# Two layers of attention and a mixture of experts: where layer 1's last four tiles add their rows

## What was changed

The constant LAST is 4. Tiles 0 to 42 add as before, even ones to `acc[0]` and odd ones to `acc[1]`. Tiles 43 to 46 all add to `acc[1]`, and tiles 44 to 46 each wait until the add of the tile just before them has landed. `acc[0]` is complete when tile 42 has landed; SyncE then loads it, into space of `feat`, and VectorE, behind its last gate step, multiplies it by the modulation row and adds it to x, in four pieces. When all adds have landed and these four pieces are done, SyncE loads `acc[1]`, and VectorE multiplies it and adds it to x. The addition of the two fields to each other is gone. Layer 0 does the same work as before.

```diff
--- before.py
+++ after.py
@@ -55,6 +55,7 @@
 UNROLL = 4
 STEADY = 7
 LAG = 7
+LAST = 4
 
 TILES = [[16 * len(range(r, n, 4)) for r in range(4)] for n in SLOTS_T]
 TILES_BEFORE = [[16 * sum(len(range(r, n, 4)) for n in SLOTS_T[:l]) for r in range(4)] for l in range(3)]
@@ -213,6 +214,7 @@
 
 
         acc_in = ptm[:, 0:2 * NT * D].rearrange("p (a t c) -> p a t c", a=2, t=NT)
+        acc_early = feat_flat[:, 0:NT * D].rearrange("p (t c) -> p t c", t=NT)
 
         ident = consts[:, 0:P]
         iota_e = consts[:, P:P + 16]
@@ -505,6 +507,13 @@
                                   mod_dram[l][:, :].rearrange("b c -> (b c)").unsqueeze(0).broadcast_to([P, B * 4 * D])
                                   ).then_inc(ld_modbc, 16)
 
+            def load_sums(a, dst):
+
+                for m in range(NT // 2):
+                    nc.sync.dma_start(dst[:, 2 * m:2 * m + 2, :],
+                                      acc[a][2 * m * P:(2 * m + 2) * P, :].rearrange("(t p) c -> p t c", p=P)
+                                      ).then_inc(sums_loaded[m], 16)
+
             for l in range(2):
                 spread_unit(sp, nc.sync, l, 0, (0,), spread[0])
                 spread_unit(sp, nc.sync, l, 1, (0,), spread[1])
@@ -557,16 +566,16 @@
                         sp.wait_ge(y_sb[0], i + 1)
                         nc.sync.dma_start(results[i * P:(i + 1) * P, :], yt[:, i % 4, :]).then_inc(y_kept[i % 4], 16)
                     continue
+                for r in (0, 2):
+                    sp.wait_ge(y_summed[r], 16 * len(range(r, n - LAST, 4)))
+                load_sums(0, acc_early)
                 sp.wait_ge(y_ps[1], n)
-                for a in ((n - 2) % 2, (n - 1) % 2):
-                    for r in (a, a + 2):
-                        sp.wait_ge(y_summed[r], TILES[1][r])
-                    for m in range(NT // 2):
-                        nc.sync.dma_start(acc_in[:, a, 2 * m:2 * m + 2, :],
-                                          acc[a][2 * m * P:(2 * m + 2) * P, :].rearrange("(t p) c -> p t c", p=P)
-                                          ).then_inc(sums_loaded[m], 16)
+                for r in range(4):
+                    sp.wait_ge(y_summed[r], TILES[1][r])
+                sp.wait_ge(x_new[1], NT // 2)
+                load_sums(1, acc_in[:, 1, :, :])
             for m in range(NT // 2):
-                sp.wait_ge(x_new[1], m + 1)
+                sp.wait_ge(x_new[1], NT // 2 + m + 1)
                 nc.sync.dma_start(out[2 * m * P:(2 * m + 2) * P, :].rearrange("(t p) c -> p t c", p=P),
                                   x[:, 2 * m:2 * m + 2, :]).then_inc(stored, 16)
             sp.wait_ge(stored, 16 * (NT // 2))
@@ -644,10 +653,12 @@
                 def add_rows(i):
 
                     pool.wait_ge(y_sb[l], i + 1)
-                    if i >= 2:
-                        pool.wait_ge(y_summed[(i - 2) % 4], 16 * ((i - 2) // 4) + 16)
+                    tail = i >= SLOTS_T[1] - LAST
+                    before = i - 1 if i > SLOTS_T[1] - LAST else i - 2
+                    if before >= 0:
+                        pool.wait_ge(y_summed[before % 4], 16 * (before // 4) + 16)
                     nc.gpsimd.indirect_dma_start(
-                        out=acc[i % 2][:, :], out_offset=bass.IndirectOffsetOnAxis(ap=token[:, i:i + 1], axis=0),
+                        out=acc[1 if tail else i % 2][:, :], out_offset=bass.IndirectOffsetOnAxis(ap=token[:, i:i + 1], axis=0),
                         in_=yt[:, i % 4, :], in_offset=None, compute_op=ALU.add).then_inc(y_summed[i % 4], 16)
 
                 pool.wait_ge(zeroed, 16 * (2 + l + 1))
@@ -922,25 +933,30 @@
                     modulation_columns(0)
                 dve.wait_ge(xhat_ready[l], (b + 1) * TB)
 
-            def combine(l, b):
+            def combine(b):
 
                 for m in (2 * b, 2 * b + 1):
                     rng = slice(2 * m, 2 * m + 2)
-                    dve.wait_ge((acc_loaded, sums_loaded)[l][m], 64 if l == 0 else 32)
-                    if l == 0:
-                        for t in (2 * m, 2 * m + 1):
-                            count(nc.vector.tensor_scalar(acc_in[:, 0, t, :], acc_in[:, 0, t, :], gate[:, t, 0:1], None, ALU.mult))
-                        settle()
-                        for t in (2 * m, 2 * m + 1):
-                            count(nc.vector.scalar_tensor_tensor(acc_in[:, 0, t, :], acc_in[:, 1, t, :], gate[:, t, 1:2],
-                                                                 acc_in[:, 0, t, :], ALU.mult, ALU.add))
-                        settle()
-                    else:
-                        link(nc.vector.tensor_tensor(acc_in[:, 0, rng, :], acc_in[:, 0, rng, :], acc_in[:, 1, rng, :], ALU.add))
+                    dve.wait_ge(acc_loaded[m], 64)
+                    for t in (2 * m, 2 * m + 1):
+                        count(nc.vector.tensor_scalar(acc_in[:, 0, t, :], acc_in[:, 0, t, :], gate[:, t, 0:1], None, ALU.mult))
+                    settle()
+                    for t in (2 * m, 2 * m + 1):
+                        count(nc.vector.scalar_tensor_tensor(acc_in[:, 0, t, :], acc_in[:, 1, t, :], gate[:, t, 1:2],
+                                                             acc_in[:, 0, t, :], ALU.mult, ALU.add))
+                    settle()
                     link(nc.vector.tensor_tensor(acc_in[:, 0, rng, :], acc_in[:, 0, rng, :],
                                                  modbc[:, b, 3, :].unsqueeze(1).broadcast_to([P, 2, D]), ALU.mult))
-                    nc.vector.tensor_tensor(x[:, rng, :], x[:, rng, :], acc_in[:, 0, rng, :], ALU.add).then_inc(x_new[l], 1)
-                    dve.wait_ge(x_new[l], m + 1)
+                    nc.vector.tensor_tensor(x[:, rng, :], x[:, rng, :], acc_in[:, 0, rng, :], ALU.add).then_inc(x_new[0], 1)
+                    dve.wait_ge(x_new[0], m + 1)
+
+            def add_sums(m, src, landed):
+
+                rng = slice(2 * m, 2 * m + 2)
+                dve.wait_ge(sums_loaded[m], 16 * landed)
+                link(nc.vector.tensor_tensor(src[:, rng, :], src[:, rng, :],
+                                             modbc[:, m // 2, 3, :].unsqueeze(1).broadcast_to([P, 2, D]), ALU.mult))
+                return nc.vector.tensor_tensor(x[:, rng, :], x[:, rng, :], src[:, rng, :], ALU.add)
 
             for l in range(2):
                 if l == 0:
@@ -975,7 +991,7 @@
                 for n in range(EARLY):
                     split_fill(n)
                 if l == 1:
-                    combine(0, 1)
+                    combine(1)
                     normalise(1, 0, 1)
 
 
@@ -1322,11 +1338,15 @@
                 for s in range(SLOTS_T[l], SLOTS_T[l] + 3):
                     dve_step(0, s)
 
-                combine(l, 0)
                 if l == 0:
+                    combine(0)
                     normalise(1, 0, 0)
                 else:
-                    combine(1, 1)
+                    for m in range(NT // 2):
+                        add_sums(m, acc_early, 1).then_inc(x_new[1], 1)
+                    dve.wait_ge(x_new[1], NT // 2)
+                    for m in range(NT // 2):
+                        add_sums(m, acc_in[:, 1, :, :], 2).then_inc(x_new[1], 1)
 
 
         @block.tensor
```

## What the kernel has to compute

```python
def ffn(h):                                  # layer 1, over all 1,024 tokens
    t = h * rsqrt(mean(h * h) + EPS) * norm_w
    vals, idx = top_k(t @ gate_w.T + gate_b, 4)
    G = zeros((M, 16)).at[arange(M)[:, None], idx].set(softmax(vals))
    u = einsum('mh,eoh->emo', t, w1) + b1[:, None, :]
    a = minimum(u[..., ::2], LIMIT)
    b = clip(u[..., 1::2], -LIMIT, LIMIT)
    y = einsum('emi,edi->emd', a * sigmoid(ALPHA * a) * (b + 1.0), w2) + b2[:, None, :]
    return h + einsum('me,emd->md', G, y)

h = layernorm(x) * (1 + ca) + sa
x = x + ga * attention(h)
h = layernorm(x) * (1 + cb) + sb
x = x + gb * ffn(h)
```

## The kernel as it stood

| | us |
|---|---|
| median of three runs | 639.69 |
| lowest and highest | 639.0, 643.16 |
| profiled execution, its own time | 646.13 |
| profiled execution, span | 644.3 |
| PE busy | 508.8 |
| DVE busy | 355.6 |
| POOL busy | 224.3 |
| indirect adds (L649), 47 | 74.4 on GpSimd, 1583 ns each |

### Its profile

How to read it: one execution, slowest core, us unless ns; L and a number is a source line. 1 busy time by engine, 2 the same in 40 slices (tenths; PEclk the granted TensorE clock), 3 DMA queues, 4 the chain that set the end, 5 groups by cost and what they waited for, 6 DMA issues and landing times.

```text
span 644.3 us, 9619 instructions
## 1 busy us (share of the span) xinstructions
PE 508.8 (79%) x3124; PEld 331.4 (51%) x3124; DVE 355.6 (55%) x831; ACT 241.6 (37%) x530; POOL 224.3 (35%) x232
## 2 busy tenths in 40 slices
PE   4978879997759990648889899633699999999960
PEld 3444445555549980335455555433466666666640
DVE  3549676634654333395868555484654444444425
ACT  1425446643013330211555565313244444444430
POOL 2213022001044406322303121100367777777650
PEclk9989799989569995577989898955799999999995
DMA  8688053094113323189615812583134444444436
GB/s 291 89 99 106 6 124 44 13 356 191 49 53 122 124 82 90 49 108 153 89 11 81 282 37 100 147 347 114 50 57 77 82 82 74 81 77 80 66 44 200
DMA packets 37456, 69.67 MB, mean 108 GB/s; under 512 B 6916, under 2 KB 30164, under 8 KB 36520
## 3 DMA queue, kind: packets, MB, share of 16 engines
q0 software_dynamic: 14496, 31.08, 26.8%
q1 hardware_dynamic: 22632, 38.00, 19.8%
q10 hardware_dynamic: 288, 0.05, 0.0%
HBM read 38.93 MB, written 14.96 MB: 84 GB/s over the span
## 4 chain that ended last, share of the span: by engine, by line
PE 62%; DVE 13%; DMA 13%; issue 4%; ACT 3%; POOL 3%; SPq 0%; POOLq 0%; DVEq 0%; ACTq 0%
PE bank L1630 15%; PE bank L1651 9%; PE bank L1495 6%; PE bank L1465 5%; PE bank L1445 4%; DVE mx L1045 3%; DMA big<-mT 3%; PE bank L1421 3%; PE bank L1612 3%; DMA token_rows<-ptm 2%; PE bank L1383 2%; DMA big<-parts 2%; PE bank L1639 2%; PE bank L1627 2%; PE bank L1598 2%
## 5 line engine op out<-in xcount | busy, mean ns | idle before, releaser
L1045 DVE TENSOR_REDUCE mx<-bank 128x4 f32<-128x512 f32 (+2 forms) x96 | 97.8, 1041 | 41.0 <-PE bank L1448 40.5
L766 ACT ACTIVATE ptm<-bank 128x512 f32<-128x512 f32 x160 | 92.4, 597 | 63.5 <-PE bank L1468 60.6
L1630 PE MATMUL bank<-big,ptm 128*128 x280 | 109.6, 515 | 0.0
L640 POOL DMA_INDIRECT ptm<-token_rows,token x70 | 69.1, 988 | 94.3 <-DVE token L1250 56.5
L649 POOL DMA_INDIRECT sums<-ptm,token x47 | 74.4, 1583 | 31.0 <-ACT ptm L843 29.4
L431 POOL DMA_DIRECT2D big<-parts x72 | 38.8, 546 | 121.9 <-DVE parts L971 58.3
L1445 PE MATMUL bank<-big 96*128 96x128 bf16 (+3 forms) x256 | 64.3, 317 | 21.2 <-DMA big<-parts 14.4
L1465 PE MATMUL bank<-big 98*128 98x128 bf16 (+3 forms) x256 | 68.0, 310 | 11.8 <-DMA big<-mT 7.2
L1651 PE MATMUL bank<-big,ptm 128*128 (+1 forms) x280 | 71.8, 378 | 0.0
L1630 PEld LDWEIGHTS bank<-big,ptm 128*128 128x128 f32 x280 | 50.9, 196 | 25.6 <-issue 23.2
L1296 DVE TENSOR_SCALAR tok<-bank 128x256 f32<-128x256 f32 x47 | 19.9, 424 | 79.0 <-PE bank L1630 78.9
(11 more groups left out here) (177 smaller groups left out, 801.9 us busy)
## 6 DMA issues: line engine op xcount, KB each, us to landing
big<-parts POOLq DMA_DIRECT2D x72, 128.0 KB, 5.9
big<-in_moe_dram SPq DMA_DIRECT2D x1, 6144.0 KB, 18.4
big<-in_moe_dram POOLq DMA_DIRECT2D x1, 4096.0 KB, 16.5
big<-in_moe_dram SPq DMA_DIRECT2D x1, 3456.0 KB, 12.1
big<-parts SPq DMA_DIRECT2D x24, 128.0 KB, 4.7
results<-ptm SPq DMA_DIRECT2D x23, 128.0 KB, 1.7
sums<-zeros SPq DMA_DIRECT2D x2, 1152.0 KB, 17.5
ptm<-zeros SPq DMA_DIRECT2D x1, 2304.0 KB, 13.8
```

The costliest lines, as they stand in the source:

```text
L640: nc.gpsimd.indirect_dma_start(out=xt[:, i % 4, :], out_offset=None, in_=xs[l][:, :], in_offset=bass.IndirectOffsetOnAxis(ap=token[:, i:i ...
L766: nc.scalar.activation(dst, src, ACT.Exp).then_inc(b_exp[l], 1)
L1045: nc.vector.tensor_reduce(mx[:, g % 2, :].rearrange("p (j i) -> p j i", j=HG)[:, j0:j0 + n, i], a_view(c), AX.X, ALU.max).then_inc(a_max[l ...
L1630: last = nc.tensor.matmul(dst, xtT[:, off % 2, k, :], moe_w1(l, k, e), start=False, stop=(k == KD - 1))
```

## Timing with the edit

New time over old: 1.0054, so slower.

| | before | after |
|---|---|---|
| median of 22 runs each, us | 642.09 | 645.84 |
| lowest and highest, us | 637.86, 645.82 | 641.13, 648.38 |
| ratio, with its 95% interval | | 1.0054 [1.0035, 1.0072] |
| profiled execution, its own time, us | 646.13 | 645.79 |
| profiled execution, span, us | 644.3 | 643.9 |

The changed kernel is 0.54% slower, 642.09 x 0.0054 = 3.5 us; the ratio is not the quotient of the two medians, which lie 3.75 us apart. The direction was foretold, the size and the level were not: 645.84 us lies above the range. Ratios leave out executions that took over 1.5% more than the fastest of the same kernel: none in this table, two of twelve (644.86 and 645.26 us) of the kernel with LAST 2 further down. With 22 runs instead of three the kernel before has a median of 642.09 us, 2.4 us above the 639.69 that the forecast started from; that is one part of the miss.

What follows compares the result with a forecast made beforehand. It took the tail's chain of waits (indirect adds, loads of the sums, VectorE's final pass) as the bound, not PE. Terms +5.3 - 2.9 - 0.4 = +2.0 us gave 641.7 us, range 639.6 to 644.4.

Steps and rivals of the forecast that it cites:

- Four adds run one behind the other: Tail adds of tiles 43 to 46: 617.63 + 4 x 3.8 + 3 x 0.73 = 635.0 us for the last landing.
- The early load beside the first of them: First of the four last adds shares DMA engines with the other field's load; last landing at 635.4 instead of 635.0 us.
- VectorE's early eight operations: VectorE's final pass: the eight operations on the early field fit well into the wait for the adds.
- Four operations fewer behind the last load: VectorE's final pass: eight operations instead of twelve stay behind the last load, saving 4 x 0.73 = 2.9 us.
- The first load is 0.4 us shorter: Load behind the last landing: 2.91 us with the other field's load still draining, some 0.4 us shorter alone.
- The level: Time of the kernel before to which the +2.0 us was added: 639.69 us, giving 641.7 us.
- If all four serial adds took 4.90 us: Strongest way to a real slowdown, at the tail adds: last landing 639.4, time 646.1 us; slower by over 1% given 0.05.

## Review

### Why the prediction had the direction right and the size wrong

The main cause of the slowdown: the last four tiles' adds, of which two could be in flight at once on two fields before, now run one behind the other on one, and the last of them lands 13.27 us behind ScalarE's last scaled output instead of 6.71, so 6.56 us later, while VectorE's final pass gets only 3.29 us shorter (8.69 to 5.40). The difference is the loss: 3.21 us in the traces, 3.5 us (0.54%, interval 0.35 to 0.72%) in 22 runs each. Both halves were also seen apart. With the four adds in a row but no load and no VectorE work beside them, the last landing came 11.40 us behind the last scaled output, 4.69 us later than before: that is the part of the order alone, and the early load beside the first of the four adds made up the other 1.87 us. With the adds left alternating and only the final pass split, the rest of the kernel behind the last scaled output took 19.79 us instead of 20.94, and 12 runs gave 0.9972 of the time before (0.9943 to 1.0001): a gain that is not certain. With two tiles in the one field instead of four it took 20.13 us, and 12 runs gave 0.9967 (0.9937 to 0.9996), or 0.9974 by the means of all of them: no slower than before and perhaps a little faster, where four tiles are slower.

Point by point:

- Four adds run one behind the other, each 3.8 us to land and 0.73 us to the next start. Right. Undisturbed, starts followed one another after 4.38, 4.41 and 4.51 us, and the four took 17.12 us; 4 x 3.8 + 3 x 0.73 = 17.4 had been counted.
- The early load beside the first of them costs 0.4 us. This is the step that failed, as a size: no row gave the 0.4. The load was issued 0.44 us after the start of tile 43's add, and that add landed after 5.1 us instead of the usual 3.8; with VectorE's early pass moved away and the load kept it was 5.7, with the load moved away too 3.65. The four adds took 19.00 us in the changed kernel, 19.11 with the load and without VectorE's early pass, and 17.12 without both: 1.9 us, not 0.4, and the load alone accounts for it. Together with the term above, the last landing moved by 6.56 us where 5.3 had been foretold. The only landing read beforehand that had such a load beside it took 4.90 us, 1.1 more than the median, and its load had started 1.14 us after the add; the forecast charged less than half of even that, though its load was to start closer behind the add.
- VectorE's early eight operations fit into the wait for the adds. Right: they ran from 617.03 to 622.44 us, and the last load was issued at 633.22. Whether they were quite free is open: GpSimd's span of the add that started among them was 1.95 us against 1.55 for the three others, and with the pass moved away it was 1.55 and the gap to the next add 0.3 us shorter, but the four adds together took no less (19.11 us after 19.00). The Trainium skill, "SBUF — State Buffer", section "Who interferes with whom", says that a VectorE instruction with two SBUF inputs contends with a GpSimd instruction that reads SBUF. By that rule, if starting the add counts as such a read, the 1.95 us would be GpSimd held back by the `tensor_tensor` that had begun 0.17 us before; the traces agree only in part, since with two tiles in the one field an add started 0.04 us after a `tensor_tensor` kept its 1.55 us, and the VectorE operation took 0.77 instead of 0.69.
- Four operations fewer behind the last load, 2.9 us. Right in kind, 3.29 measured. The new loop also no longer waits for one piece before it begins the next: pieces follow after 1.34 us (635.95 to 637.29), less than the sum of two steps of 0.73.
- The first load is 0.4 us shorter without the other field's load. Too much: from the landing of the last add to VectorE's first operation it was 2.93 us after 3.00. The load itself went from 2.91 to 2.64 us in the chains; the hand-over to it was longer. This took 0.3 us more from the forecast gain; the shorter pass gave 0.4 us back.
- The level. The forecast added its effect to a median of three runs, 639.69 us. Over 22 runs the same kernel has 642.09, with single executions from 637.86 to 645.82. Of the 4.1 us by which 645.84 exceeds the forecast of 641.7, 2.4 are this. Either miss alone would have stayed inside the range of 639.6 to 644.4: 642.09 + 2.0 = 644.1, and 639.69 + 3.5 = 643.2.
- If all four serial adds took 4.90 us, the time would be 646.1. The number came close to the measured 645.84 by luck: the landings were 5.1, 4.11, 3.72 and 3.86 us, so the first was delayed, the second a little and the last two not; the level made up the rest.

What the sum was worth can be read off the runs. Without any delay by the load and VectorE, the changed kernel would lose 1.9 us less, and so be 1.3 us slower still (24.15 - 1.88 = 22.27 us against 20.94); this is an estimate, no such kernel was run. By it four serial adds are too many for this pass, also when each follows the last after an undisturbed 4.4 us.

Why the load delays the add is not shown beyond the coincidence and its removal. Both use the core's 16 DMA engines: with the load beside it their busy share was 1.10 and they moved up to 353 GB/s while tile 43's add was in flight, at most 0.61 and 84 GB/s without it (one trace each, 1 us windows). The Trainium skill, "DMA: Bandwidth & Descriptors", section "Queues, rings and completion order", says that each engine takes turns between the queues for which it has work, a packet at a time; the slower landing is in keeping with that, and nothing here tells it from contention in the memory.

### What to carry to other kernels

Two accumulators whose adds alternate let two landings overlap; merging the tail into one makes its adds follow each other at about 4.4 us (3.7 to land and 0.7 to the next start), so the number of tiles merged has to be held against the work that the free accumulator lets one do early. Here one wait on a neighbour could be paid for (LAST 2, 0.3% faster at the edge of the noise), three could not (LAST 4, 0.5% slower). Charge a bulk load issued some 0.4 us behind a short indirect add on the chain with the 1.3 to 2 us that it cost here, take a smaller price from a row when it is issued later, and add a forecast effect only to a level measured over enough runs.

### What the runs showed of the hardware that was not expected

How much a 1 MB load delays the landing of an indirect add of 128 rows seems to hang on how soon behind the add's start it is issued, over single observations, one kernel to a row:

| load issued after the add's start, us | the add landed after, us | kernel |
|---|---|---|
| 0.41 | 5.7 | early load, VectorE's pass late |
| 0.44 | 5.1 | changed kernel |
| 1.14 | 4.9 | kernel before |
| 1.27 | 4.1 | alternating adds, split pass |
| 1.58 | 3.9 | two tiles in the one field |
| none | 3.7 | both loads late |

At 1.58 us little is left of the delay; in the same kernel the next add, started 3.07 us behind the load's issue, landed after 4.0. But the order is not sure in detail: two loads issued 0.03 us apart gave 5.7 and 5.1 us, two issued 0.13 us apart 4.9 and 4.1. An early load held back by about a microsecond might, by this table, give most of the 1.9 us back; that was not tried.
